# Post-LN decoder layer on eight cores: another order of the steps

### What does this kernel compute?

```python
# x: (32, 56, 128), ctx: (32, 1500, 128), 16 heads of 8, 32 features
q, k, v = split(x @ w_qkv)                       # linear attention
qp, kp = elu1(q @ proj), elu1(k @ proj)          # per head; elu1(x) = x+1 or exp(x)
attn = (qp @ (kp.T @ v)) / (qp @ kp.sum(0) + 1e-8)
x = layernorm(x + attn @ w_out + b_out)
q, k, v = x @ Wq.T + bq, ctx @ Wk.T + bk, ctx @ Wv.T + bv
x = layernorm(x + softmax(q @ k.T / sqrt(8)) @ v @ Wo.T + bo)   # 16 heads, 1500 keys
h = x @ W1 + b1                                  # 512 wide
h = h + 0.1 * (cos(th) * wr + sin(th) * wi) * wi * sin(th + 0.1 * h)
x = layernorm(x + relu(h) @ W2 + b2)
```

### Which lines change?

Only the string `ORDER` differs. It holds the same steps, each once, in another order; the code that emits each step is untouched. The banks of the ring, which follow from the order, are dealt out by the same rule. The whole diff:

```diff
--- before.py
+++ after.py
@@ -87,68 +87,69 @@
 
 
 ORDER = """
-    warm.0 shift.0 kq.0 expand kq.1 values kfeat.0 qfeat.0 weight_halves exps.0.0 fill.0 fill.3 exps.0.1 kfeat.1 elu.0.0
-    exps.1.0 kv.0 K.0.0 elu.0.1 mask.0 shift.1 attend.0 elu.1.0 divide.0 copies K_high.0.0 split.1.0 K.0.1
-    copy_a.0 turn_a.0 qbias.0 rest.0.0 stats.0 apply.0 K_high.0.1 split.1.1 out.0 K_full.0.0 K_high.0.2 stack.0 ones.0
-    split.1.2 mask.1 K.0.2 V_out.0.0 V.0.0 kv.1 qmax.0 copy_x1.0 K_full.0.1 turn_x1.0 ones.1 qfeat.1 heads.0 queries.0
-    K_full.0.2 fill.2 M.0.0 M.0.1 V.0.1 highs.0 rest.0.1 K.1.0 exps.1.1 V.0.2 elu.1.1 lows.0 M.0.2 attend.1 rest.0.2 divide.1
-    M.0.3 M.0.4 M.0.5 fill.5 split.2.0 V_out.0.1 K.1.1 diag.0 M.0.6 turn_a.1 diag.1 fill.4 M.0.7 K_high.1.0 K_full.1.0
-    V_out.0.2 M.0.8 split.2.1 out.1 rest.1.0 copy_a.1 K.1.2 K_high.1.1 M.0.9 M.0.10 K_full.1.1 K_high.1.2 stats.1
-    fill.1 qbias.1 M.0.11 rest.1.1 M.0.12 V.1.0 M.0.13 K.2.0 apply.1 K_full.1.2 V_out.1.0 split.2.2 K_high.2.0 M.0.14
-    K_full.2.0 M.0.15 copy_x1.1 rest.1.2 V.1.1 V_out.1.1 K_high.2.1 M.0.16 M.0.17 turn_x1.1 V.1.2 M.0.18 M.0.19 qmax.1 K.2.1
-    K_full.2.1 rest.2.0 rest.2.1 M.0.20 rowmax.0 split.3.0 M.1.0 shift.2 V_out.1.2 queries.1 highs.1 K_high.2.2 M.1.1 M.1.2
-    K.2.2 placed.0 fill.7 K_full.2.2 place.0 heads.1 V_out.2.0 M.1.3 V.2.0 M.1.4 V_out.2.1 M.1.5 V.2.1 M.1.6
-    S.0.0 V_out.2.2 V.2.2 lows.1 shift.3 M.1.7 M.1.8
-    S.0.1 stack.1
-    S.0.2 diag.2 M.1.9 K_high.3.0 K_full.3.0 split.3.1 PV.0.0 K.3.0 M.1.10
-    S.0.3 stack.2 rest.2.2 M.1.11
-    S.0.4 split.3.2 PV.0.1 M.1.12 K_high.3.1 M.1.13 K_full.3.1 K.3.1 M.1.14
-    S.0.5
-    S.0.6 M.1.15 M.1.16 PV.0.2 M.1.17 K_high.3.2 M.1.18 K_full.3.2 PV.0.3 M.1.19 M.1.20 rest.3.0 K.3.2
-    S.0.7 rowmax.1 M.2.0 PV.0.4 M.2.1 M.2.2
-    S.0.8 M.2.3 PV.0.5 M.2.4 M.2.5
-    S.0.9 qmax.2 PV.0.6 M.2.6 rest.3.1
-    S.0.10 angles_in
-    S.0.11 placed.1 M.2.7 V.3.0 PV.0.7 PV.0.8 place.1 PV.0.9 PV.0.10 PV.0.11 V_out.3.0 O.0
-    S.1.0 V_out.3.1 coefficient
-    S.1.1 V.3.1 V.3.2 PV.1.0 M.2.8 V_out.3.2 M.2.9
-    S.1.2
-    S.1.3 PV.1.1 M.2.10
-    S.1.4 M.2.11 M.2.12 PV.1.2 M.2.13
-    S.1.5 M.2.14 ones.2 PV.1.3 qmax.3
-    S.1.6 M.2.15 M.2.16
-    S.1.7 PV.1.4 M.2.17 M.2.18 PV.1.5
-    S.1.8 M.2.19 M.2.20
-    S.1.9 M.3.0 PV.1.6 rowmax.2 PV.1.7 M.3.1 M.3.2
-    S.1.10 PV.1.8 place.2 PV.1.9 placed.2 M.3.3 M.3.4
-    S.1.11 PV.1.10
-    S.2.0 M.3.5 M.3.6
-    S.2.1 PV.1.11
-    S.2.2 O.1 M.3.7 M.3.8 M.3.9 rest.3.2
-    S.2.3 stack.3 PV.2.0 M.3.10 PV.2.1 T.0 normalise.0 M.3.11
-    S.2.4 M.3.12 PV.2.2 M.3.13 copy_z.0 Z.0
-    S.2.5
-    S.2.6 store.0 M.3.14 PV.2.3 M.3.15 M.3.16 residual_y.0
-    S.2.7 Y.0 M.3.17
+    warm.0 shift.0 expand kq.0 kq.1 values elu.0.0 kfeat.0 qfeat.0 fill.3 exps.0.0 fill.0 elu.0.1 kfeat.1 kv.0 exps.0.1
+    mask.0 weight_halves K.0.0 exps.1.0 shift.1 K_high.0.0 divide.0 elu.1.0 K_full.0.0 rest.0.0 attend.0 K.0.1 turn_a.0
+    split.1.0 K_high.0.1 qbias.0 stats.0 apply.0 split.1.1 ones.0 out.0 copies stack.0 split.1.2 kv.1 copy_a.0 K_full.0.1
+    V.0.0 V_out.0.0 ones.1 rest.0.1 copy_x1.0 mask.1 qmax.0 K.0.2 turn_x1.0 K_high.0.2 heads.0 qfeat.1 queries.0 K_full.0.2
+    diag.0 rest.0.2 exps.1.1 highs.0 fill.2 V_out.0.1 M.0.0 M.0.1 elu.1.1 K_high.1.0 V.0.1 K.1.0 rest.1.0 V.0.2 lows.0
+    K_full.1.0 V_out.0.2 M.0.2 split.2.0 split.2.1 K_high.1.1 attend.1 divide.1 fill.5 M.0.3 copy_a.1 M.0.4 diag.1 K.1.1
+    M.0.5 M.0.6 turn_a.1 rest.1.1 M.0.7 out.1 K.1.2 stats.1 K_high.1.2 M.0.8 K_full.1.1 M.0.9 M.0.10 qbias.1 K_full.1.2
+    V_out.1.0 fill.1 M.0.11 M.0.12 split.2.2 V.1.0 apply.1 M.0.13 K_high.2.0 K_full.2.0 K.2.0 M.0.14 V_out.1.1 V_out.1.2
+    copy_x1.1 K_high.2.1 M.0.15 V.1.1 rest.1.2 M.0.16 K_full.2.1 qmax.1 M.0.17 turn_x1.1 rest.2.0 highs.1 heads.1 V.1.2
+    stack.1 K_high.2.2 rest.2.1 M.0.18 M.0.19 K.2.1 M.0.20 queries.1 split.3.0 rowmax.0 K_full.2.2 M.1.0 V_out.2.0 M.1.1
+    M.1.2 K.2.2 V.2.0 placed.0 fill.7 place.0 fill.4 M.1.3 M.1.4 V_out.2.1 V.2.1 M.1.5
+    S.0.0 M.1.6 shift.2 V_out.2.2 lows.1 V.2.2
+    S.0.1 M.1.7 M.1.8
+    S.0.2 shift.3 K_high.3.0 M.1.9 K.3.0 split.3.1 K_full.3.0 M.1.10
+    S.0.3
+    S.0.4 K_high.3.1 M.1.11 rest.2.2 K_full.3.1 PV.0.0 split.3.2 qmax.2 M.1.12 M.1.13 K.3.1 M.1.14
+    S.0.5 stack.2
+    S.0.6 K_high.3.2 M.1.15 M.1.16 M.1.17 PV.0.1 PV.0.2 M.1.18 M.1.19 K.3.2 M.1.20 K_full.3.2 M.2.0
+    S.0.7
+    S.0.8 rowmax.1 M.2.1 M.2.2 PV.0.3 PV.0.4 rest.3.0 M.2.3 M.2.4
+    S.0.9 PV.0.5 M.2.5 M.2.6
+    S.0.10 M.2.7 angles_in
+    S.0.11 PV.0.6 place.1 placed.1 PV.0.7 V_out.3.0 coefficient PV.0.8 PV.0.9 V_out.3.1 V_out.3.2 PV.0.10 V.3.0 V.3.1 V.3.2
+    O.0
+    S.1.0 PV.0.11 M.2.8 M.2.9
+    S.1.1 M.2.10
+    S.1.2 PV.1.0 PV.1.1 M.2.11
+    S.1.3
+    S.1.4 M.2.12 qmax.3 M.2.13 PV.1.2
+    S.1.5 M.2.14 M.2.15 PV.1.3
+    S.1.6 rest.3.1 M.2.16 M.2.17 rest.3.2 PV.1.4
+    S.1.7 M.2.18 M.2.19
+    S.1.8 PV.1.5 M.2.20 PV.1.6 M.3.0 rowmax.2
+    S.1.9
+    S.1.10 M.3.1 M.3.2 ones.2 placed.2 PV.1.7 place.2 PV.1.8
+    S.1.11 M.3.3 M.3.4 PV.1.9 stack.3
+    S.2.0 M.3.5
+    S.2.1 M.3.6 O.1 PV.1.10 PV.1.11 M.3.7
+    S.2.2 diag.2
+    S.2.3 M.3.8 M.3.9 PV.2.0 PV.2.1 M.3.10 M.3.11
+    S.2.4 store.0
+    S.2.5 normalise.0 T.0 M.3.12 copy_z.0 PV.2.2 M.3.13 Z.0
+    S.2.6 M.3.14 PV.2.3 store.1 M.3.15 M.3.16
+    S.2.7 residual_y.0 Y.0 M.3.17
     S.2.8
-    S.2.9 stats.2 M.3.18 M.3.19 PV.2.4 PV.2.5 PV.2.6
-    S.2.10 M.3.20 rowmax.3
-    S.2.11 PV.2.7 placed.3 PV.2.8 place.3 PV.2.9 apply.2 PV.2.10
-    S.3.0
-    S.3.1 PV.2.11 turn_x2.0
-    S.3.2 PV.3.0 copy_x2.0 PV.3.1
-    S.3.3
+    S.2.9 stats.2 diag.3 M.3.18 M.3.19 PV.2.4 PV.2.5 PV.2.6 M.3.20
+    S.2.10
+    S.2.11 rowmax.3 PV.2.7 PV.2.8 placed.3 place.3 PV.2.9 PV.2.10 O.2
+    S.3.0 PV.2.11
+    S.3.1
+    S.3.2 turn_x2.0 PV.3.0 copy_x2.0 PV.3.1
+    S.3.3 apply.2 turns.0
     S.3.4 hidden.0
     S.3.5 PV.3.2
-    S.3.6 PV.3.3 O.2
+    S.3.6 PV.3.3
     S.3.7 PV.3.4
     S.3.8 PV.3.5
-    S.3.9 PV.3.6 turns.0 diag.3
-    S.3.10 PV.3.7 ones.3 O.3
-    S.3.11 PV.3.8 PV.3.9 PV.3.10 PV.3.11 biases.0 normalise.1 T.1 bias_y.1 Z.1 Y.1 sine_table.0 sine.0 warm.1 z.0 warm.2
-    copy_z.1 fill.6 project.0 store.1 stats.3 apply.3 turn_x2.1 hidden.1 biases.1 relu.0 copy_x2.1 warm.3
-    turns.1 warm.4 warm.5 warm.6 warm.7 z.1 stats.4 warm.8 warm.9 sine.1 relu.1 warm.10 project.1 warm.11 stats.5
-    warm.12 warm.13 warm.14 apply.4 warm.15 apply.5
+    S.3.9 PV.3.6 O.3
+    S.3.10 PV.3.7
+    S.3.11 PV.3.8 normalise.1 sine_table.0 PV.3.9 PV.3.10 PV.3.11 sine.0 copy_z.1 biases.0 T.1 bias_y.1 ones.3 z.0 Z.1 Y.1
+    fill.6 project.0 turn_x2.1 stats.3 apply.3 stats.4 hidden.1 relu.0 warm.1 copy_x2.1 warm.2 warm.3 warm.4 apply.4 warm.5
+    turns.1 warm.6 sine.1 warm.7 z.1 biases.1 project.1 warm.8 warm.9 warm.10 stats.5 warm.11 warm.12 apply.5 warm.13 warm.14
+    warm.15 relu.1
 """
 STEPS = [(kind, *map(int, at)) for kind, *at in (name.split(".") for name in ORDER.split())]
 RING_KINDS = ("K", "V", "M", "place", "T", "Z", "Y", "turn_x2")
```

### What did one profiled run look like?

One profiled execution on the slowest core, in us unless ns is written; L12 is line 12 of the kernel. 1 busy time (PEld: TensorE's weight loads), 2 busy tenths in 40 slices (PEclk: granted clock), 3 DMA queues, 4 the chain that ended last, 5 costly groups with the idle time before them and its releaser, 6 DMA issues.

```text
span 117.6 us, 4141 instructions; the slowest of 8 cores (116.1 to 117.6 us)
## 1 busy us (share of the span) xinstructions
PE 111.1 (95%) x1693; PEld 75.8 (64%) x1693; DVE 88.8 (76%) x212; ACT 81.5 (69%) x132; POOL 50.0 (43%) x70
## 2 busy tenths in 40 slices
PE   6999999899997999989999999999999999998991
PEld 4786589575564557533578746766577776776780
DVE  3257734899899999999999899999988416045682
ACT  4148357894473789993986898787679899965450
POOL 8910098999089699899950000000007000001011
PEclk9999999999999999999999999999999999999999
DMA  3999940089101920008355200000000000000001
GB/s 90 151 267 324 290 174 3 14 329 268 42 6 35 277 85 6 0 28 262 108 165 167 71 0 6 0 6 6 0 0 8 6 0 6 8 0 0 6 0 45
DMA packets 3813, 9.57 MB, mean 81 GB/s; under 512 B 593, under 2 KB 1489, under 8 KB 3794
## 3 DMA queue, kind: packets, MB, share of 16 engines
q1 hardware_dynamic: 3794, 9.30, 26.6%
HBM read 4.56 MB, written 0.13 MB: 40 GB/s over the span
## 4 chain that ended last, share of the span: by engine, by line
issue 49%; PE 27%; POOL 17%; DVE 4%; POOLq 1%; ACT 1%
POOL k_stack L399 5%; POOL k_hl L434 4%; PE psum L611 3%; PE psum L754 3%; PE psum L739 2%; PE psum L719 2%; PE psum L725 2%; DVE mx L976 2%; POOL c_hl L426 2%; PE psum L625 2%; PE psum L642 2%; POOL q_diag L456 2%; PE psum L649 2%; PE psum L669 1%; PE psum L658 1%
## 5 line engine op out<-in xcount | busy, mean ns | idle before, releaser
L976 DVE TENSOR_REDUCE mx<-psum 128x1 f32<-128x500 f32 x84 | 51.7, 671 | 1.7 <-PE psum L754 1.3
L525 ACT ACTIVATE shared<-psum 125x896 f32<-125x896 f32 x48 | 41.4, 920 | 5.7 <-PE psum L783 5.5
L420 POOL TENSOR_TENSOR rstd<-mv,minus_half 128x1 f32<-128x1 f32 x6 | 3.4, 570 | 53.6 <-DVE mv L874 53.6
L754 PE MATMUL psum<-k_hl,q_max 64*128 64x500 f16 (+1 forms) x84 | 23.8, 379 | 1.7 <-DVE mx L976 0.7
L800 PE MATMUL psum<-shared,v_ext 125*32 125x112 f32 x576 | 19.6, 263 | 0.0
L783 PE MATMUL psum<-q_diag,k_stack 64*128 64x112 f16 x384 | 17.6, 211 | 0.1
L800 PEld LDWEIGHTS psum<-shared,v_ext 125*32 125x32 f32 x576 | 13.3, 109 | 4.0 <-issue 2.7
L783 PEld LDWEIGHTS psum<-q_diag,k_stack 64*128 64x128 f16 x384 | 11.8, 94 | 5.9 <-issue 3.7
L434 POOL TENSOR_TENSOR k_hl<-k,k_hl 128x500 f16<-128x500 f32 x12 | 13.9, 1162 | 1.2 <-ACT k L506 1.1
L754 PEld LDWEIGHTS psum<-k_hl,q_max 64*128 64x128 f16 (+1 forms) x84 | 6.5, 93 | 11.0 <-DVE mx L976 5.4
L499 ACT ACTIVATE k_hl<-psum,weights_b 128x500 f16<-128x500 f32 x12 | 8.1, 679 | 6.5 <-PE psum L725 4.2
(11 more groups left out here) (157 smaller groups left out, 170.2 us busy)
## 6 DMA issues: line engine op xcount, KB each, us to landing
k_stack<-k_hl SPq DMA_DIRECT2D x24, 187.5 KB, 3.0
c_in<-ctx SPq DMA_DIRECT2D x2, 750.0 KB, 7.1
c_in<-ctx SPq DMA_DIRECT2D x3, 250.0 KB, 6.2
c_hl<-ctx SPq DMA_DIRECT2D x1, 750.0 KB, 11.0
weights_d<-pack_d SPq DMA_DIRECT2D x1, 576.5 KB, 11.7
weights_a<-pack_a SPq DMA_DIRECT2D x1, 328.0 KB, 3.3
weights_c<-pack_c SPq DMA_DIRECT2D x1, 270.0 KB, 7.0
weights_b<-pack_b SPq DMA_DIRECT2D x1, 192.5 KB, 5.0
```

The lines of the kernel that those rows point to most:

```text
L525: nc.scalar.activation(probs[0:KP, n % PBUF, :].rearrange("p (h c) -> p h c", h=2), psum[0:KP, pair:pair + 2, 0:HQ // 2], ACT.Exp, scale=SCALE
L754: nc.tensor.matmul(bank[:, 0:CH], q_max[b][part, first:first + P], k_hl[b][part, 0, c * CH:(c + 1) * CH], start=True, stop=True).then_inc( ...
L976: dve.tensor_reduce(mx[:, b, r * KC + c:r * KC + c + 1], ring_bank(step)[:, 0:CH], AX.X, ALU.max).then_inc(mx_done, 1)
```

### What were the times without the change?

| what | before |
|---|---|
| time, median of 3 | 119.17 us (119.08 to 119.31) |
| profiled execution, its own time | 119.38 us |
| its span on the slowest core | 117.6 us (8 cores: 116.1 to 117.6) |
| PE busy, weight loads | 111.1 us (95%), 75.8 us (64%) |
| DVE busy | 88.8 us (76%) |
| ACT busy | 81.5 us (69%) |
| POOL busy | 50.0 us (43%) |
| granted TensorE clock | 1.0 on all cores |

### Faster or slower?

Run time went down by 1.4%.

The new order takes 117.56 us (117.43 to 117.61), against 119.22 us of the kernel before on the same chip: a ratio of 0.9858, 95% interval 0.9845 to 0.9871, or 1.66 us less. In the profiled executions the slowest core's span went from 117.6 to 115.8 us, at a granted clock of 1.0 on all cores.

The account below looks back on a forecast made before the run. VectorE was taken to pace 22 to 91 us, ScalarE 91 to 104 us. About 0.5 us from the middle, nothing from the exponentials, 0.1 us at the end: 119.17 - 0.6, about 118.6 us; range 117.2 to 119.9 us.

Parts of the forecast that it names:

- no engine's work changes; only idle time can be won or lost: Whole kernel: every step is kept, so only idle time on the engine that paces a stage can change.
- what the prediction had looked for and put at 0.5 us: From 22 to 91 us: about 0.5 us won of VectorE's 3.14 us of idle time.
- VectorE as the engine that paces the stretch: From 22 to 91 us: VectorE, with the 84 row maxima, sets the pace, busy 65.86 of 69.00 us.
- The reason given for TensorE's 67.16 busy us of 69.00: From 22 to 91 us: mostly score matmuls waiting for the bank VectorE has yet to read, 5.4 us in 16 waits.
- The start: Ahead of the first row maximum: the same matmuls stand there in both lists, so nothing is expected.
- The exponentials and the end: From 91 us: ScalarE's left exponentials keep their length to 104 us, nothing won; the end gives 0.1 us.
- the last row maximum (M.3.20): Near 91 us: stands at the same exponential (S.2.9) in both lists, so as many exponentials are left.
- The move of the fifth norm (stats.4, apply.4) into VectorE's wait: At the end, from behind z.1 into a 1.54 us wait: about 0.1 us won, as much perhaps lost.
- The rival of the prediction: Among the maxima: moved GpSimd memsets or qmax products come late, VectorE stalls, about 120.2 us; slower by over 0.2%: chance 0.30.

### Why was the prediction right in direction and wrong in size?

The prediction held that VectorE paces the stretch of the 84 row maxima, that no engine's work changes with the order, that only its idle time (3.14 us between 22 and 91 us) can be won, that 0.5 us of it would be, that the start and the last exponentials give nothing and the end 0.1 us; 118.6 us in all. Measured: 117.56 us against 119.22, a gain of 1.66 us where 0.6 us was forecast.

**What failed is the step "no engine's work changes; only idle time can be won or lost".** The list of instructions was unchanged, but their durations depend on what GpSimd does at that moment. From VectorE's first row maximum to the step that closes the last of the four batch entries, on the slowest cores, its busy time fell by 2.16 us (65.68 to 63.52) and its idle time by 0.07 us (2.82 to 2.75): the gain came out of the part that the prediction took as fixed.

**The main cause: the new order keeps VectorE's SBUF instructions apart from GpSimd's in the stretch that VectorE paces.** In the old order the 128x128 scaling of the second layer norm (apply.1) started 0.02 us behind a GpSimd subtraction of 1.13 us and took 1.19 us; in the new one GpSimd is idle then, and it takes 0.28 us. Moving that one instruction one maximum earlier in the old order, with nothing else changed, took 0.85 us off the stretch and 0.73 us off the time (118.44 us). The other is a cast of the fourth context, 0.99 us before beside a GpSimd product and 0.41 us after; putting that product, one GpSimd step, back beside the cast in the new order made it 1.09 us, its part of the stretch 0.69 us longer, and the time 117.94 us, about 0.4 us more. Together they are 0.91 + 0.58 = 1.49 of the 2.23 us by which the stretch shrank. Each was shown in one of the two orders only, so their effects on the time need not add up.

The Trainium skill, "SBUF — State Buffer", section "Who interferes with whom", says that casts and scalings of VectorE that use both of its SBUF ports, and its instructions with two SBUF inputs when GpSimd reads SBUF, contend with GpSimd, and that whichever issues first holds the shared ports for its whole instruction, while a reduction never contends. This trace agrees: 0.28 against 1.19 us for the scaling, 0.41 against 0.99 us for the cast, and all 84 maxima, read from PSUM beside whatever GpSimd did, took 660 to 680 ns.

**Not every stall costs its length.** A third one was removed as well: a two-input elu step, 1.35 us before and 0.68 us after. But VectorE then idles 0.49 and 0.17 us for matmuls behind it, and with that stall removed in the old order the stretch to the end of the first batch entry did not shorten (16.78 us with it gone, 16.77 us with it there). Removing the cast's stall in the old order also gave only 0.17 of 0.56 us, so what the cast is worth depends on the order around it.

**The rest is argued and not shown.** Of the 0.7 us that are left of the 2.23, about 0.2 is no gain of the order: the core that was slowest before had a wait of 0.21 us that the seven others lack. On six of those the stretch took 68.30 to 68.33 us before, and on all cores 66.27 to 66.30 us after, so the order won about 2.0 us there. That leaves about 0.5 us. It lies in VectorE's idle time, apart from the 0.66 us just named, and so is what the prediction had looked for and put at 0.5 us. No run isolates it: crossing the two orders (old order on VectorE and GpSimd, new on the others) took 123.26 us through new waits, in part at a lower granted clock, and settles nothing.

**VectorE as the engine that paces the stretch** was right: one VectorE instruction moved alone shortened it by 0.85 us. The reason given for TensorE's 67.16 busy us of 69.00, its waits for VectorE's bank, was not: those 5.4 us are idle time of its weight loads and no part of its busy time.

**The start** was forecast to give nothing, since the same matmuls stand ahead of the first maximum in both orders. They do, but VectorE's steps there cost about 0.4 us: a cast met GpSimd, took 2.07 in place of 0.41 us, and the first maximum started at 22.62 in place of 22.19 us (from the first norm's statistics on, 6.27 in place of 5.90 us).

**The exponentials and the end** held in sum: from the close of the last entry to the end of the span both orders take 26.91 us. Within it, to the last exponential took 12.32 us in place of 12.07, and the end behind it 14.59 in place of 14.84, 0.25 us against the 0.1 us forecast. The prediction read the last row maximum (M.3.20) as standing at the same exponential in both lists; in the old one it stands behind the exponential S.2.10, in the new one ahead of it. In the traces the last exponential of the third entry (S.2.11) ended 0.71 us behind the close before and 1.00 us after, which is about the 0.25 us lost there. The move of the fifth norm (stats.4, apply.4) into VectorE's wait did not hold up the next step: the norm ends at 108.1 us and that step starts at 108.21.

**The rival of the prediction**, a late GpSimd step that stalls the maxima, did not come; GpSimd's influence came through its meetings with VectorE, not through lateness.

The long durations could be read before the change was run: of six scalings of one shape the median took 286 ns and the longest 1189 ns, of six casts the median 414 ns and the longest 987 ns. The prediction looked at waits and idle time only.

Predicted 118.6 us and 117.2 to 119.9 us; the time lies in the range, near its lower end. That the range held it was luck in part, since most of the gain came by a way that the prediction had ruled out.

### What carries over to other kernels?

Ahead of pricing a new order, list the instructions of the pacing engine by shape and look for single ones that take much longer than their likes, with no wait shown: on VectorE, see what GpSimd runs at that time. In a stretch that VectorE paces, put its SBUF-to-SBUF casts, scalings and two-input steps where GpSimd waits for something else, and leave the meetings to stretches where VectorE has slack. Each move shifts the later meetings, so the durations have to be read again behind every one.

### What did the runs show that was not expected?

A tiny instruction can be held as long as a large one: when a GpSimd product of 0.93 us was moved beside it in the old order, a 128x4 step of the angle chain took 0.82 us in place of 0.17, and all 0.65 us went into its stretch.

A VectorE instruction that waits doesn't always get the next turn: in the new order the cast that began at 18.41 us, behind a GpSimd subtraction that ended at 19.49, took 2.07 us, through the memset of 0.73 us that followed from 19.43. GpSimd seems to be held in turn: the subtraction that followed the stalled elu step in the old order took 1.58 us in place of 1.13.
